# Attention 1 of a two-layer transformer kernel: folding the second key tile's probabilities into the first for the softmax sums

## Chip, cores and metric

The kernel runs on the 8 cores of one Trainium2 chip as a single launch. The metric is the device time of the slowest core in microseconds (us). The five engines of a core are named as the profile names them: PE (TensorE), PEld (its weight loads), DVE (VectorE), ACT (ScalarE), POOL (GpSimd) and SP (SyncE, which issues DMAs here).

## What is computed

Each core takes one of 8 batch elements, with 256 tokens (T) of 256 channels, through two layers. Layer 0 is an attention and a mixture of experts, layer 1 a differential attention (attention 1) and a gated feed-forward part; each part is preceded by a modulated layer norm. The change is in attention 1 alone:

```python
s1 = jnp.einsum('bhtd,bhsd->bhts', q1, k1) * scale + mask      # mask: causal
s2 = jnp.einsum('bhtd,bhsd->bhts', q2, k2) * scale + mask
a1 = jax.nn.softmax(s1, axis=-1)
a2 = jax.nn.softmax(s2, axis=-1)
diff = a1 - lam * a2
out = jnp.einsum('bhts,bhsd->bhtd', diff, v)
...
mean = jnp.mean(out, axis=(1, 3), keepdims=True)
var = jnp.var(out, axis=(1, 3), keepdims=True)
```

There are 16 query heads and 4 key and value heads. The sums that the change speaks of are the denominators of the two softmaxes.

## The kernel before

All tensors of a core stay in SBUF. Attention 1 is written out by engine, one function for each, and the engines meet at semaphores; nothing reorders the instructions of an engine's queue, so the order of the code is the order of the queue.

The 16 heads with 2 halves each make 32 softmaxes of 256 queries over 256 keys. They are worked in 8 **sets** (SETS) of 4 heads and one half. The probabilities lie with the keys on the partitions and the queries along the free axis. There are two key tiles of 128 keys. As the mask is causal, key tile 1 (what the page calls tile 2, the second one) matters only for queries 128 to 255. So a set has three **chunks** of 128x512 values (CHUNKS = 24, numbered m): chunk `a` is key tile 0 of heads 0 and 1 with all 256 queries, chunk `b` the same for heads 2 and 3, and chunk `c` key tile 1 of all four heads for the last 128 queries. Set 0 has them in the order a, b, c, every later set in the order c, a, b (`chunk_part`). The chunks lie in a ring of 8 slots (`c.probs`, PROB_SLOTS).

A chunk goes through these steps:

- PE, `keys(m)` (lines 1122 and 1125): scores of the chunk into a PSUM bank. The row maxima are already part of these scores: for them PE computes the scores once more with the queries on the partitions (`rows`, lines 1086 to 1094), DVE takes the maxima (lines 1291 and 1293), PE turns them (line 1102), ACT copies them out (line 1232) and SP places them by DMA as extra rows of the operands.
- ACT, `exps(m)` (line 1239): the exponential into the slot of the ring. From chunk 8 on it waits until the slot's last reader, the values' pass of an older set, is done (`o_done`).
- POOL, `cut(m)` (line 1396): an affine select that clears what the causal mask forbids. It touches 256 columns of a chunk a or b (a narrow cut, 128x256) and all 512 of a chunk c (a wide cut, 128x512). After the cuts of chunks 6, 9, 12 and 15 POOL also multiplies a quarter of the output weights by the gate (`gate_weights`, line 491).

When the three chunks of a set are cut, PE weighs them (`weigh`, line 1136): the sums' pass has a stationary tile of ones, the values' pass the values. Each pass has 4 matmuls of 256 columns (key tile 0) and 4 of 128 columns (key tile 1), one for each head; the stationary tile is 32 columns wide, so head j of the set works in column group j of the PE array and writes to PSUM partitions 32j to 32j+31. Sums and values of set n share the PSUM bank 2 + n % 2, in its two halves; the last set's sums go to bank 0.

ACT then takes the logarithm of the sums (`log_sums`, line 1245) and the exponential of its negative (`invert`, line 1250), DVE multiplies the values by it (`scale_set`, lines 1303 and 1305), adds the two halves of a group of 4 heads (`take_group`, line 1311) and collects statistics (line 1314, then line 1321). PE averages these over partitions (`means`, `variances`, line 1152), in three batches of groups, and projects (`project`, line 1169) after the last one.

The order by chunk is set by a few constants. In its step m, PE makes the keys of chunk m (from chunk 15 on those of chunk m + 1), the rows of twelve chunks ahead while there are any, and, where m = 3n + 4, sums and values of set n. ACT takes the logarithm of set n ahead of the exponential of chunk 3n + 6, and the inverse behind it. DVE scales set n in step 3n + 7. The last set's passes, the second averaging ahead of them and the last one behind stand after the loop.

Of the kernel before, what the change touches and what calls it, by code (L numbers as in the profile page):

```python
# [434 lines left out]
def pairs_of(ap):  # L435
    return ap.rearrange("p (j n) -> p j n", j=4)
# [57 lines left out]
def sums_bank(n, last):  # L494

    return 0 if n == last else 2 + n % 2
# [508 lines left out]
def attention1_parts(sb, sem, c):  # L1005
# [5 lines left out]
    o.heads_out = c.q_stack[1][:, 0:GROUPS * T].rearrange("p (f n) -> p f n", f=GROUPS)  # L1011
    o.gn_stats = sb("gn_stats", [P, GROUPS, 6], F32)
# [6 lines left out]
     o.wo_gated) = (  # L1019
        sem(f"a1_{n}") for n in ("scores_done", "max_done", "max_turned", "max_rows_ready",  # L1020
                                 "keyed_done", "exp_done", "cut_done", "sums_done", "o_done", "logged", "inverted",
                                 "scaled", "out_ready", "y_done", "x_added", "wo_gated"))
# [53 lines left out]
def attention1_tensor(pe, c, q, o, next_mo):  # L1076
# [63 lines left out]
    def sums(n):  # L1140
        pe.wait_ge(o.cut_done, 3 * (n + 1))

        wait_from_one(pe, o.scaled, n - 1)
        weigh(n, sums_bank(n, SETS - 1), T, lambda kt: c.ones[:, :], o.sums_done)

    def values(n):
        weigh(n, 2 + n % 2, 0, lambda kt: q.v[:, kt, n // 2, :], o.o_done)
# [34 lines left out]
    for m in range(CHUNKS):  # L1182
        if m < LATE:
            keys(m)
        if LATE <= m + 1 < CHUNKS:
            keys(m + 1)
        if m + ROWS_AHEAD1 < CHUNKS:
            rows(m + ROWS_AHEAD1)
        if turned_at(m) is not None:
            turn_maxima(turned_at(m))  # L1190
        n = set_at(m, WEIGH_AFTER)
        if n is not None:
            sums(n)
            values(n)
        if m == AVERAGE0:
            means(0)
        if m == VARIANCE0:
            variances(0)

    means(1)  # L1200
    sums(SETS - 1)
# [22 lines left out]
def attention1_scalar(a, c, o):  # L1224
# [9 lines left out]
    def exps(m):  # L1234
        a.wait_ge(o.keyed_done, m + 1)

        if m >= PROB_SLOTS:
            a.wait_ge(o.o_done, (m - PROB_SLOTS) // 3 + 1)
        a.activation(c.probs[:, m % PROB_SLOTS, :], ps[:, key_bank(m), :], ACT.Exp, scale=SCALE).then_inc(o.exp_done, 1)  # L1239

    def log_sums(n):
        a.wait_ge(o.sums_done if n == SETS - 1 else o.o_done, n + 1)

        wait_from_one(a, o.inverted, n)
        a.activation(c.log_sum[:], ps[:, sums_bank(n, SETS - 1), T:2 * T], ACT.Ln).then_inc(o.logged, 1)
# [140 lines left out]
def attention1_gpsimd(g_, c, o):  # L1386
# [11 lines left out]

    for m in range(CHUNKS):
        cut(m)  # L1400

        if m in GATED_AFTER:
            gate_weights(g_, c, o, GATED_AFTER.index(m), o.mo)
# [492 lines left out]
```

## Time and profile before

| | before |
|---|---|
| median of 3 runs | 191.6 us (191.44 to 191.78) |
| the profiled execution's own time | 190.94 us |
| its span, slowest core (first to last instruction) | 189.2 us (cores 188.6 to 189.2) |
| PE busy | 172.6 us (91%) |
| DVE busy | 120.5 us (64%) |
| ACT busy | 105.1 us (56%) |
| POOL busy | 93.6 us (49%) |
| chain that ended last, by engine | PE 68%, DVE 13%, ACT 6%, issue 5%, DMA 4% |
| granted clock of TensorE, mean of the cores | 0.994 to 1.000 |

The span runs from the first to the last instruction of the slowest core; 1.7 us of the profiled execution's own time lie around it. All positions below are microseconds from the start of the span on that core. The chunk loop of attention 1 runs from 128.0 to 156 us. A line of the trace is the line of the code that issued the instruction. An f32 matmul of the code is two records in the trace. Matmul records end later than their streaming does, since the array still drains; the next one has begun by then, so the length of a pass is best read from where the next one starts.

### The profile page before, as it was taken

Reading aid. Unit: us, or ns where it says so; the run is one execution under the profiler, and the core shown is the slowest. Engines: PE = TensorE matmul, PEld = TensorE weight load, DVE = VectorE, ACT = ScalarE, POOL = GpSimd, SP = SyncE. Lnnn points to the kernel's source line nnn. Section 1 sums busy time; section 2 is a strip of 40 time slices with the busy share of each in tenths; the row PEclk is TensorE's granted clock in tenths of the full one; section 3 lists DMA queues with packets and bytes.
Section 4 is the critical chain, followed back from the end, with each engine's and each line's share of the span. In section 5 each row is a group of like instructions: output and inputs, shape, how many; then the busy total and the mean of one; then the engine's idle time right before and its main releaser. Section 6 shows DMA issues by size and latency. Waiting matters only on the chain.

```text
span 189.2 us, 3899 instructions; the slowest of 8 cores (188.6 to 189.2 us)
## 1 busy us (share of the span) xinstructions
PE 172.6 (91%) x1379; PEld 138.6 (73%) x1379; DVE 120.5 (64%) x311; ACT 105.1 (56%) x229; POOL 93.6 (49%) x97
## 2 busy tenths in 40 slices
PE   7898799899899999999999997898999888999990
PEld 2547677557699999999997786564665555789980
DVE  5548897734767665544446899798653676646542
ACT  4228449991377666666665409816558872163330
POOL 8821992398009888778883047473465730000000
PEclk9999999999999999999999999999999999999999
DMA  4899441006202898989997000000000000000001
GB/s 134 210 311 320 155 151 68 0 5 166 83 3 82 175 276 247 234 248 271 271 254 227 3 0 0 0 6 2 1 5 1 4 0 5 0 0 0 3 0 57
DMA packets 9459, 18.83 MB, mean 100 GB/s; under 512 B 1440, under 2 KB 4288, under 8 KB 9440
## 3 DMA queue, kind: packets, MB, share of 16 engines
q1 hardware_dynamic: 9152, 18.24, 33.7%
q10 hardware_dynamic: 288, 0.34, 0.5%
q8 instruction: 11, 0.18, 0.4%
q14 instruction: 8, 0.07, 0.1%
HBM read 18.28 MB, written 0.26 MB: 98 GB/s over the span
## 4 chain that ended last, share of the span: by engine, by line
PE 68%; DVE 13%; ACT 6%; issue 5%; DMA 4%; SPq 1%; POOL 1%; DVEq 0%; ACTq 0%; POOLq 0%
PE ps L790 21%; PE ps L831 10%; PE ps L1136 5%; DMA wmod<-in_wmod 3%; PE ps L153 3%; PE ps L107 3%; PE ps L589 2%; PE ps L1125 2%; PE ps L296 2%; PE ps L1086 2%; PE ps L430 2%; PE ps L1169 2%; PE ps L577 2%; PE ps L565 2%; PE ps L820 1%
## 5 line engine op out<-in xcount | busy, mean ns | idle before, releaser
L730 POOL TENSOR_TENSOR w_lo<-w_raw,w_hi 128x768 fp32r<-128x768 f32 x30 | 55.3, 1850 | 27.6 <-ACT w_hi L722 19.2
L790 PE MATMUL ps<-q_rows,w_hi 128*128 128x256 f32 x240 | 44.5, 284 | 0.0
L790 PEld LDWEIGHTS ps<-q_rows,w_hi 128*128 128x128 f32 x240 | 37.4, 192 | 0.4 <-issue 0.4
L790 PE MATMUL ps<-q_rows,w_lo 128*128 128x256 f32 x120 | 33.7, 283 | 0.0
L831 PE MATMUL ps<-w_hi,q_rows 128*128 128x256 f32 x120 | 26.2, 285 | 0.5 <-DVE q_rows L875 0.5
L722 ACT ACTIVATE w_hi<-w_raw 128x768 fp32r<-128x768 f32 x24 | 20.0, 844 | 9.6 <-PE ps L831 9.6
L790 PEld LDWEIGHTS ps<-q_rows,w_lo 128*128 128x128 f32 x120 | 23.0, 192 | 0.0
L831 PEld LDWEIGHTS ps<-w_hi,q_rows 128*128 128x128 f32 x120 | 20.7, 191 | 0.9 <-DVE q_rows L875 0.9
L867 DVE TENSOR_TENSOR ps<-probs,ps 128x256 f32<-128x256 f32 x22 | 9.4, 429 | 18.5 <-PE ps L820 18.4
L107 PE MATMUL ps<-warm 128*128 128x512 bf16 x59 | 19.4, 417 | 1.3 <-DVE warm L1731 1.3
L1396 POOL TENSOR_SCALAR_AFFINE_SELECT probs<-probs 128x256 f32<-128x256 f32 (+1 forms) x24 | 11.7, 490 | 13.5 <-ACT probs L1239 13.3
L843 ACT ACTIVATE probs<-ps 128x256 f32<-128x256 f32 x30 | 11.5, 384 | 11.5 <-PE ps L790 11.4
L862 DVE TENSOR_TENSOR probs<-probs,ps 128x256 f32<-128x256 f32 x30 | 12.6, 420 | 8.0 <-ACT probs L843 6.3
L1239 ACT ACTIVATE probs<-ps 128x512 f32<-128x512 f32 x24 | 13.7, 584 | 6.1 <-PE ps L1125 5.4
L831 PE MATMUL ps<-w_lo,q_rows 128*128 128x256 f32 x60 | 17.0, 283 | 0.0
L1291 DVE TENSOR_REDUCE unit_maxima<-ps 128x2 f32<-128x512 f32 x16 | 10.4, 684 | 2.0 <-PE ps L1088 1.6
L831 PEld LDWEIGHTS ps<-w_lo,q_rows 128*128 128x128 f32 x60 | 11.5, 192 | 0.0
L669 DVE TENSOR_REDUCE maxima<-ps 128x2 f32<-128x512 f32 x16 | 9.9, 685 | 2.0 <-PE ps L540 1.9
L296 PE MATMUL ps<-w_attn,h 128*128 128x256 f32 (+2 forms) x48 | 10.9, 383 | 0.3 <-ACT h L260 0.3
L296 PEld LDWEIGHTS ps<-w_attn,h 128*128 128x128 f32 x48 | 7.9, 190 | 3.6 <-issue 1.9
L107 PEld LDWEIGHTS ps<-warm 128*128 128x128 bf16 x59 | 6.2, 108 | 5.9 <-issue 2.4
L639 ACT ACTIVATE probs<-ps 128x512 f32<-128x512 f32 x16 | 9.0, 601 | 1.3 <-PE ps L565 1.1
(176 smaller groups left out, 350.1 us busy)
## 6 DMA issues: line engine op xcount, KB each, us to landing
w_raw<-in_w_tiles SPq DMA_DIRECT2D x30, 384.0 KB, 5.2
wmod<-in_wmod SPq DMA_DIRECT2D x8, 256.0 KB, 5.7
w_attn<-in_w_attn SPq DMA_DIRECT2D x4, 320.0 KB, 6.0
w_attn<-in_w_attn SPq DMA_DIRECT2D x2, 512.0 KB, 9.6
wmod<-in_wmod SPq DMA_DIRECT2D x1, 1024.0 KB, 10.9
x_tokens<-in_x ACTq DMA_DIRECT2D x1, 256.0 KB, 3.2
w_attn<-in_w_attn SPq DMA_DIRECT2D x1, 256.0 KB, 8.5
q_rows<-max_rows SPq DMA_DIRECT2D x16, 2.0 KB
```

The source lines that it names most:

```text
L107: pe.matmul(c.ps[:, bank, :], c.warm[:, 0:P], c.warm[:, :], start=True, stop=True)
L296: mm = pe.matmul(c.ps[:, bank, at:at + hi - lo], c.h[:, k, t * P:(t + 1) * P], c.w_qkv[:, k, lo:hi], start=(k == 0), stop=(k == KD - 1))
L669: v.tensor_reduce(c.maxima[h // PER_GROUP][:, :, h:h + 1], ps[:, row0_bank(h), :].rearrange("p (q k) -> p q k", q=BT), AX.X, ALU.max).then ...
L722: eng.activation(w.hi[t % W_SLOTS][:], w.raw[:, t % RAW_SLOTS, :], ACT.Copy).then_inc(w.hi_done, 1)
L730: g.tensor_tensor(w.lo[t % W_SLOTS][:], w.raw[:, t % RAW_SLOTS, :], w.hi[t % W_SLOTS][:].bitcast(F32), ALU.subtract)\
L790: mm = pe.matmul(c.ps[:, up_bank(n), part * T:(part + 1) * T], a[:, at:at + P], b[:, k, :], start=(first and e == 0), stop=(last and e == ...
L831: mm = pe.matmul(c.ps[:, y_bank(t), 0:D], a[:, n % 2, t * P:(t + 1) * P], b[:, 2 * KD * P:], start=(n == m.first and e == 0), stop=(n == m ...
L843: a.activation(c.silu[:, n % 2, :], c.ps[:, up_bank(n), 0:T], ACT.Silu).then_inc(m.sems.silu_done, 1)
L862: v.tensor_tensor(c.act[:, n % 2, :], c.silu[:, n % 2, :], c.ps[:, up_bank(n), T:2 * T], ALU.mult)\
L1239: a.activation(c.probs[:, m % PROB_SLOTS, :], ps[:, key_bank(m), :], ACT.Exp, scale=SCALE).then_inc(o.exp_done, 1)
L1291: v.tensor_reduce(o.maxima[p][:, 1, i:4:2], by_half(bank), AX.X, ALU.max).then_inc(o.max_done, 1)
L1396: g_.affine_select(out=at, in_=at, compare_op=ALU.is_ge, fill=0.0, base=0, pattern=[[0, count], [1, P]], channel_multiplier=-1).then_inc(o ...
```

## The change

The sums of sets 0 to 6 no longer stream key tile 1 by itself. POOL adds chunk c to the last 128 queries of chunks a and b, two adds of 128x256 for a set (`fold`), into one of two buffers in a tile that is free at that time (`o.folded`, in `k_stack`). The sums' pass (`folded_sums`) then streams, for each head, the first 128 queries of key tile 0 and the 128 folded ones: 4 x 2 matmuls of 128 columns in place of 4 of 256 and 4 of 128. It stands in PE's step 3n + 5, one chunk behind the values, which stay in step 3n + 4. ACT's waits on `o_done` become waits on `sums_done`. The last set keeps its whole sums' pass. Chunks a and b themselves stay as they are, for the values.

```diff
+    o.folded = [c.k_stack[0][:, n * 4 * P:(n + 1) * 4 * P] for n in range(2)]
...
-    def sums(n):
+    def values(n):
         pe.wait_ge(o.cut_done, 3 * (n + 1))
 
         wait_from_one(pe, o.scaled, n - 1)
-        weigh(n, sums_bank(n, SETS - 1), T, lambda kt: c.ones[:, :], o.sums_done)
-
-    def values(n):
         weigh(n, 2 + n % 2, 0, lambda kt: q.v[:, kt, n // 2, :], o.o_done)
+
+    def folded_sums(n):
+        pe.wait_ge(o.folded_done, 2 * (n + 1))
+        for j in range(4):
+            for first, probs in ((0, prob_chunk(c, n, "ab"[j // 2])[:, (j % 2) * T:(j % 2) * T + P]),
+                                 (P, o.folded[n % 2][:, j * P:(j + 1) * P])):
+                mm = pe.matmul(ps[VT * j:VT * (j + 1), 2 + n % 2, T + first:T + first + P], c.ones[:, :], probs,
+                               start=True, stop=True, skip_group_check=True)
+        mm.then_inc(o.sums_done, 1)
+
+    def last_sums():
+        pe.wait_ge(o.cut_done, 3 * SETS)
+        weigh(SETS - 1, sums_bank(SETS - 1, SETS - 1), T, lambda kt: c.ones[:, :], o.sums_done)
...
         if n is not None:
-            sums(n)
             values(n)
+        n = set_at(m, WEIGH_AFTER + 1)
+        if n is not None and n < SETS - 1:
+            folded_sums(n)
...
         if m >= PROB_SLOTS:
-            a.wait_ge(o.o_done, (m - PROB_SLOTS) // 3 + 1)
+            a.wait_ge(o.sums_done, (m - PROB_SLOTS) // 3 + 1)
...
-        a.wait_ge(o.sums_done if n == SETS - 1 else o.o_done, n + 1)
+        a.wait_ge(o.sums_done, n + 1)
...
+    def fold(n, part):
+
+        g_.wait_ge(o.cut_done, 3 * n + 3 if part == "b" or n == 0 else 3 * n + 2)
+
+        wait_from_one(g_, o.sums_done, n - 1)
+        i = "ab".index(part)
+        g_.tensor_tensor(pairs_of(o.folded[n % 2])[:, 2 * i:2 * i + 2, :], by_half(prob_chunk(c, n, part))[:, :, P:T],
+                         pairs_of(prob_chunk(c, n, "c"))[:, 2 * i:2 * i + 2, :], ALU.add).then_inc(o.folded_done, 1)
+
     for m in range(CHUNKS):
         cut(m)
+        n, part = chunk_part(m)
+        if n < SETS - 1 and part == "b" and n > 0:
+            fold(n, "a")
+            fold(n, "b")
+        if n == 0 and part == "c":
+            fold(n, "a")
+            fold(n, "b")
 
         if m in GATED_AFTER:
             gate_weights(g_, c, o, GATED_AFTER.index(m), o.mo)
```

On POOL, in the middle of the loop, the queue of before has the cuts of sets 1 to 3 and the first gate multiplications like this (L1396 is a cut, 128x512 a wide and 128x2x128 a narrow one, L491 a gate):

```order
L1396 AFFINE_SELECT probs<-probs 128x512 x2
L1396 AFFINE_SELECT probs<-probs 128x2x128 x2
L1396 AFFINE_SELECT probs<-probs 128x512
L491 TENSOR_TENSOR w_attn<-w_attn,gate1a 128x256
L1396 AFFINE_SELECT probs<-probs 128x2x128 x2
```

and the changed one, from the same place on (L1409 is a cut, L1418 a fold, whose output lies in `k_stack`):

```order
L1409 AFFINE_SELECT probs<-probs 128x512
L1418 TENSOR_TENSOR k_stack<-probs 128x256 x2
L1409 AFFINE_SELECT probs<-probs 128x512
L1409 AFFINE_SELECT probs<-probs 128x2x128 x2
L1418 TENSOR_TENSOR k_stack<-probs 128x256 x2
L1409 AFFINE_SELECT probs<-probs 128x512
L491 TENSOR_TENSOR w_attn<-w_attn,gate1a 128x256
L1409 AFFINE_SELECT probs<-probs 128x2x128 x2
```

The two folds of a set now stand between its last cut and the first cut of the next set.

On PE, in steps 4 and 5 of the loop, the queue of before has the two passes of set 0 (L1136) and, behind them, the keys of chunk 5 (L1125), rows for the maxima (L1092, L1094), a turn (L1102) and the keys of chunk 6 (L1122):

```order
L1088 MATMUL ps<-mask_bf,ident_bf 128x2x128
L1136 MATMUL ps<-probs,ones 32x256 x4
L1136 MATMUL ps<-probs,ones 32x128 x4
L1136 MATMUL ps<-probs,values 32x256 x4
L1136 MATMUL ps<-probs,values 32x128 x4
L1125 MATMUL ps<-q_rows,k_pad 128x512
L1092 MATMUL ps<-k_pad,q_rows 128x256 x2
L1094 MATMUL ps<-mask_bf,ident_bf 128x512
L1102 MATMUL ps<-consts_t,unit_maxima 4x128 x2
L1122 MATMUL ps<-q_rows,k_pad 128x512
```

In the changed queue the values (L1137) stand alone there, and the sums (L1152, in this kernel the line of the folded pass) behind the turn:

```order
L1089 MATMUL ps<-mask_bf,ident_bf 128x2x128
L1137 MATMUL ps<-probs,values 32x256 x4
L1137 MATMUL ps<-probs,values 32x128 x4
L1126 MATMUL ps<-q_rows,k_pad 128x512
L1093 MATMUL ps<-k_pad,q_rows 128x256 x2
L1095 MATMUL ps<-mask_bf,ident_bf 128x512
L1103 MATMUL ps<-consts_t,unit_maxima 4x128 x2
L1152 MATMUL ps<-probs,ones 32x128
L1152 MATMUL ps<-k_stack,ones 32x128
```

The pair of L1152 stands there four times, once for each head and column group; so two matmuls of the same column group follow each other, where before the four groups took turns.

## Rows read from the trace of the kernel before

**Rows 1.** Windows by set: stretch, its length, each engine's busy time, clock, DMA.

```profile
132.38:136.11 3.73, 3.73 (x45) 2.28 (x44) 1.97 (x4) 2.01 (x6) 1.33 (x3) 1.00 0.00 1
...
146.23:149.07 2.84, 2.37 (x35) 1.40 (x35) 1.76 (x3) 2.31 (x6) 2.24 (x4) 1.00 0.00 1
```

The engines of these two rows stand in the order PE, PEld, DVE, ACT, POOL, each with its number of instructions.

**Rows 2.** The chain that ended last, 132 to 156 us: start, length, what.

```profile
132.45 1.44 PE ps L1136 x32
133.88 0.43 PE ps L1125
...
135.00 0.23 PE ps L1122
...
152.27 0.49 DVE q_stack L1305
...
154.61 1.48 PE ps L1136 x32
```

**Rows 3.** Timeline of PE: start, length, line, operation, shape, count, [idle before].

```profile
132.38 0.86 PE L1136 MATMUL ps<-probs,ones 128*32 128x256 f32 x16
133.05 0.83 PE L1136 MATMUL ps<-probs,values 128*32 128x256 f32 x16
...
141.28 0.50 PE L1125 MATMUL ps<-q_rows,k_pad 128*128 128x512 f32 x1
...
154.25 0.35 PE L1152 MATMUL ps<-row_moments,consts_t 128*128 128x1 f32 x2 [0.34 <-DVE row_moments L1321]
154.54 0.86 PE L1136 MATMUL ps<-probs,ones 128*32 128x256 f32 x16
```

**Rows 4.** Windows from 132.37 us, line 1136 alone: records begun (x).

```profile
132.37:132.40 0.03, 0.02 (x4) 1.00 0.00 0
132.37:132.60 0.23, 0.22 (x4) 1.00 0.00 0
132.37:132.65 0.28, 0.27 (x8) 1.00 0.00 0
```

**Rows 5.** Timeline of POOL, before the loop and in it.

```profile
117.12 1.43 POOL L395 TENSOR_TENSOR q_stack<-roped,q_stack 128x256 fp32r<-128x256 f32 x2
...
142.58 0.41 POOL L1396 TENSOR_SCALAR_AFFINE_SELECT probs<-probs 128x256 f32<-128x256 f32 x1 [0.84 <-ACT probs L1239]
143.79 0.64 POOL L1396 TENSOR_SCALAR_AFFINE_SELECT probs<-probs 128x512 f32<-128x512 f32 x1 [0.80 <-ACT probs L1239]
144.39 0.73 POOL L491 TENSOR_TENSOR w_attn<-w_attn,gate1a 128x256 f32<-128x256 f32 x1
145.07 0.41 POOL L1396 TENSOR_SCALAR_AFFINE_SELECT probs<-probs 128x256 f32<-128x256 f32 x1
...
147.37 0.73 POOL L491 TENSOR_TENSOR w_attn<-w_attn,gate1a 128x256 f32<-128x256 f32 x1
148.05 0.95 POOL L1396 TENSOR_SCALAR_AFFINE_SELECT probs<-probs 128x256 f32<-128x256 f32 x2
149.48 0.63 POOL L1396 TENSOR_SCALAR_AFFINE_SELECT probs<-probs 128x512 f32<-128x512 f32 x1 [0.47 <-ACT probs L1239]
...
152.03 0.64 POOL L1396 TENSOR_SCALAR_AFFINE_SELECT probs<-probs 128x512 f32<-128x512 f32 x1 [0.87 <-ACT probs L1239]
153.21 0.89 POOL L1396 TENSOR_SCALAR_AFFINE_SELECT probs<-probs 128x256 f32<-128x256 f32 x2 [0.55 <-ACT probs L1239]
```

**Rows 6.** Timeline of ACT, around the logarithm of set 5.

```profile
150.65 0.39 ACT L1245 ACTIVATE roped<-ps 128x256 f32<-128x256 f32 x1
151.27 0.60 ACT L1239 ACTIVATE probs<-ps 128x512 f32<-128x512 f32 x1 [0.23 <-PE ps L1122]
151.76 0.41 ACT L1250 ACTIVATE roped<-roped 128x256 f32<-128x256 f32 x1
```

**Rows 7.** Timeline of DVE: two of the four adds of halves.

```profile
142.89 0.42 DVE L1311 TENSOR_TENSOR q_stack<-q_stack 128x256 f32<-128x256 f32 x1
...
147.53 0.85 DVE L1311 TENSOR_TENSOR q_stack<-q_stack 128x256 f32<-128x256 f32 x1
```

More of the change, by code:

```diff
@@ L1018, in attention1_parts @@
      o.cut_done, o.sums_done, o.o_done, o.logged, o.inverted, o.scaled, o.out_ready, o.y_done, o.x_added,
-     o.wo_gated) = (
+     o.wo_gated, o.folded_done) = (
         sem(f"a1_{n}") for n in ("scores_done", "max_done", "max_turned", "max_rows_ready",
                                  "keyed_done", "exp_done", "cut_done", "sums_done", "o_done", "logged", "inverted",
-                                 "scaled", "out_ready", "y_done", "x_added", "wo_gated"))
+                                 "scaled", "out_ready", "y_done", "x_added", "wo_gated", "folded_done"))
     o.max_in = [sem(f"a1_max_in{j}") for j in range(MAX_SLOTS)]
@@ L1200, in attention1_tensor @@
     means(1)
-    sums(SETS - 1)
+    last_sums()
     values(SETS - 1)
```

## The prediction

> **What bounds the kernel now.** I write c(n), a(n), b(n) for the three chunks of set n; from set 1 on they run in this order, and b(n) is the last one that set n waits for. I read the windows by set, then the chain of waits, then the timelines of PE, GpSimd (POOL), DVE and ACT. In the windows, look at PE's busy time against the stretch: 3.73 of 3.73 us in the stretch of set 0, but 2.37 of 2.84 us in that of set 4, where POOL is busy 2.24 us [rows 1]. So the early sets are bound by PE's own work, and in the late ones PE waits. The chain says the same: PE alone at first, and at 152.27 us DVE's scaling of set 5 (L1305) [rows 2], whose statistics PE awaits for 0.34 us before the averaging matmul (L1152) at 154.25 us; the last set's sums start right behind it, at 154.54 us [rows 3]. The chain then goes through those sums [rows 2] to the projection and the end, so I count a shift of their start, 154.54 us, as the shift of the whole.
>
> **The change, part by part.**
>
> *Columns.* The sums' pass of set 0 starts at 132.38 us and the values' pass at 133.05 us [rows 3]: 0.67 us for 384 columns in each of the four column groups. The new pass has 256: 0.67 x 256/384 = 0.45 us, 0.22 us less.
>
> *A second visit to the 32-column layout.* In the chain the two passes of a set take 1.44 us, of which 2 x 0.67 = 1.34 us is streaming: 0.10 us to get in. The key matmul behind them takes 0.43 us, an undisturbed one 0.23 us [rows 2]: 0.20 us to get out. The folded pass stands alone and pays these 0.30 us again. Per set that PE bounds, 0.30 - 0.22 = 0.08 us more: about 0.2 us over sets 0 to 2. In the later sets PE's idle time takes it (0.47 us in set 4's stretch [rows 1]), so the columns that the change saves are worth nothing by themselves.
>
> *Four groups side by side.* The 0.45 us hold if the column groups run abreast as now. Of the sums' pass of set 0, four records have begun by 132.40 us, still four by 132.60 us, eight by 132.65 us [rows 4]. The program has eight f32 matmuls there, and the trace sixteen records, so each is two in a row on its group; four begin together all the same, so PE reaches past a waiting one to the next groups. In the new order each group has four records in a row instead of two, and I take it that PE reaches past those too. The Trainium skill (TensorE: Matmul & The Clock Gate, Part 3, the mechanism) says that matmuls are strictly first in, first out, with no reordering; these counts don't bear that out. If it held for the longer rows, the pass would run its groups one after another; that is rival 2.
>
> *The move.* What stands right behind the values is reached 0.67 us sooner, less 0.08 us for each folded pass already made. The keys of b(3) (L1125 at 141.28 us [rows 3]) come 0.67 - 2 x 0.08 = 0.51 us sooner, and so does its cut, which waited for ACT: 142.58 to 142.07 us [rows 5].
>
> *The folds on GpSimd.* There are 14, in the same queue as the cuts, and the four gate multiplications of sets 2 to 5 stay in it. No row shows a fold. Below, 0.41 us bounds it, a narrow cut, which has as many elements and one input; above, I take 0.90 us: 0.73 and the 0.17 us by which the pair of cuts at 148.05 us is stretched (0.95 us, where 0.37 and 0.41 us would do). I take the rows of the same size and operands: the gate multiplication (L491) has 0.73 us, and two of L395 take 1.43 us [rows 5]. An instruction in a full queue starts 0.04 us or so before the last one ends: 143.79, 144.39, 145.07 us make 0.60 us for a wide cut and 0.68 us for a gate [rows 5]. A fold is then 0.69 us, a narrow cut 0.37 us. A set takes POOL 0.60 + 0.68 + 2 x 0.37 + 2 x 0.69 = 3.40 us with a gate and 2.72 us without. Set 4's stretch in the rows of before has 2.84 us [rows 1], and POOL's idle times ahead of the wide cuts (0.80, 0.47, 0.87 us [rows 5]) are smaller than two folds. So from b(3) on POOL never waits, and the walk is:
> b(3) at 142.07, its folds at 142.44 and 143.13, c(4) at 143.82 us (143.79 before); c(5) 3.40 us on, at 147.22; c(6) at 150.62 (149.48 before); c(7) 2.72 us on, at 153.34 (152.03 before); b(7) ends 0.60 + 0.37 + 0.41 us on, at 154.72 (154.10 before: 153.21 and the pair's 0.89) [rows 5]. With PE right behind, the last sums start near 154.75 us, 0.2 us late.
> The Trainium skill (GPSIMD Engine Reference, 3.1, elementwise) gives 4497 ns for a two-input add of 2048 elements; an eighth of it is an estimate of 0.56 us for a fold, and with 0.17 us less for each of six folds the loss worked out below would be gone. The rows at hand show 0.73 us for such an instruction, and I go by them.
>
> *The reciprocals, one chunk later.* The logarithm of set n now waits for the folded pass. For set 5 the second fold ends where c(6) starts, at 150.66 us; the pass starts right behind, streams 0.45 us and ends some 0.2 us after that (the values' records end 0.83 us after they began, though they stream 0.67 us [rows 3]): the logarithm starts near 151.4 instead of 150.65 us [rows 6]. Behind it in ACT's queue stands the exponential of chunk 21, which began at 151.27 us after 0.23 us of waiting for its keys [rows 6]; now it starts at 151.4 + 0.39 - 0.1 = 151.7 us (an instruction there starts 0.1 us before the last one ends), 0.4 us late, and with it the inverse, DVE's scaling, the statistics and the averaging matmul for which PE waited already. So the last sums start 0.4 us late by this way, later than by the cuts.
>
> *Both engines on SBUF at once.* DVE's add of the two halves (L1311, two inputs) takes 0.42 us alone and 0.85 us beside POOL's gate of 147.37 us [rows 5, 7]. That of group 2 stands on the way to the averaging matmul, and now falls near 153.2 us (152.27 and 0.4 us, and the scaling's 0.49 us [rows 2]), into the last fold and the cut of c(7). Between 0 and 0.43 us; 0.2 us, as only part of it is covered.
>
> *What costs nothing.* The exponentials wait for the sums instead of the values before they reuse one of 8 slots: chunk 20 needs set 4's folded pass, whose folds end before c(5), at 147.2 us, and its own cut comes at 151.6 us. A fold waits for the sums of two sets before. PE's wait for the folds holds up the keys of the chunk after next, for which POOL has no time before its own backlog is done. If that backlog weren't there, each of these would be late by a part of a fold, 0.7 us at most.
>
> *Sum.* The later of 0.2 and 0.4 us counts, so 0.4 us, and 0.2 us: **+0.6 us**. The profiled execution has 190.94 us, of which 189.2 us is the span: 191.5 us for it. The median of the runs, 191.6 us, is 0.66 us above the profiled one; with the same +0.6 us it becomes **192.2 us**. With a fold of 0.90 us the eight folds of sets 3 to 6 take 8 x 0.17 = 1.4 us more on POOL's full stretch: up to 193.6 us.
>
> **Rivals.**
> 1. *Not slower: the folds fit into POOL's gaps.* The place is the same queue, the point is the length of a fold. The 0.4 us of the reciprocals hangs on the folds of sets 3 to 5, six of them: it is gone at 0.73 - 0.4/6 = 0.66 us. Towards the lower bound, 0.41 us, PE's shorter way from cut to keys shows: some 0.2 us of the 0.51 us by which the keys come sooner, the rest lost in ACT's queue; 191.4 us, and 191.0 us at best. For it: a narrow cut is that short, and POOL has idle time before the wide cuts [rows 5]. Against: three instructions of the right size agree within 0.03 us. The figure that the Trainium skill has for an add, named above, falls on this side.
> 2. *The folded pass runs its column groups not abreast.* With two at a time it takes 0.90 us, 0.45 us more, in sets 0 to 2 where nothing hides it: 0.9 to 1.35 us by the time POOL's full stretch begins, so 193.1 to 193.6 us; one at a time 1.8 us, 1.35 us more per set, 195 us and above. The first-in, first-out rule of the Trainium skill named above would make it so. For it: four records of a group in a row instead of two. Against: the counts [rows 4].
> 3. *No difference.* What is late is caught up, or the change doesn't do in time what it says in columns: the 0.22 us saved and the 0.30 us paid cancel, and the end of the stage keeps PE's 0.34 us of idleness. 191.6 us.
>
> **How the numbers follow.** The forecast, POOL full and the reciprocals late, has a chance of 0.62, with a range of its own of 191.7 to 193.0 us; rival 1 has 0.15, rival 2 0.12, rival 3 0.11. About 0.2% (0.38 us) is what a measurement of this kernel can tell from no change. Slower by more: three quarters of the forecast (0.46) and rival 2, 0.58. Within: 0.15 of the forecast, half of rival 1, most of rival 3, 0.32. Faster: the rest, 0.10. The range goes from 191.2 us (rival 1 without its best end) to 193.6 us (rival 2 with two groups at a time); it leaves out the serial half of rival 2, the best end of rival 1 and a little of the forecast, about 1 in 10.
>
> **What would show it.** Right: two POOL adds per set at 0.7 to 0.75 us; POOL without idle time ahead of the wide cuts of sets 4 to 7; the wide cut of set 6 near 150.6 and that of set 7 near 153.3 us; a folded pass of 0.45 us with 4 records begun at once; PE idle ahead of the last averaging or the last sums; the last sums near 155.1 us. Wrong: a fold under 0.66 us, idle time of POOL ahead of the wide cuts of sets 5 to 7 (rival 1), or a folded pass of 0.9 us and more (rival 2). The place where I am least sure is the half-covered contention and the two ways that end within 0.2 us of each other.

## The result, and the profile after

The changed kernel takes 193.51 us, the median of four runs (193.20 to 193.57), against 191.6 us before. The ratio is 1.0087, with a 95% interval of 1.0074 to 1.0100: 1.4 to 1.9 us slower, where 0.6 us was forecast. The range of the prediction holds it, near its upper end.

| | before | after |
|---|---|---|
| median | 191.6 us | 193.51 us |
| profiled execution | 190.94 us | 193.57 us |
| its span, slowest core | 189.2 us | 191.8 us |
| first cut (its start in the span) | 129.35 us | 130.38 us |
| last set's sums, counted from the first cut | 25.19 us | 26.78 us |
| end of the span, counted from the first cut | 59.85 us | 61.45 us |

The two spans differ by 2.6 us, and 1.03 us of that lies ahead of the first cut, before any line of the change has run. On the eight cores of the profiled run of before the first cut starts between 129.00 and 129.35 us, on those of after between 129.34 and 130.38 us, and the page shows the slowest core, which entered last. So from here on I count times **from the start of the first cut**: 129.35 us of the span before, 130.38 us after. What then remains is +1.59 us at the last sums and +1.59 us at the end. These 1.59 us are all made in this stage, and nothing behind it gives any back. The eight cores of a run agree on them: the last sums start 25.14 to 25.22 us behind a core's own first cut before, and 26.75 to 26.78 us after.

Windows of the profile after, for the same two stretches as in [rows 1], from one set's pass to the next set's (length, PE, PEld, DVE, ACT, POOL, granted clock, DMA share, GB/s):

```profile
133.41:137.28 3.87, 3.87 (x45) 2.20 (x44) 1.98 (x4) 2.52 (x7) 3.86 (x8) 1.00 0.01 2
147.32:150.93 3.61, 2.58 (x36) 1.30 (x36) 1.58 (x5) 2.52 (x7) 3.61 (x7) 1.00 0.03 6
```

Set 0 still keeps PE busy without a gap, for 3.87 us instead of 3.73. In set 4's stretch, which grew from 2.84 to 3.61 us, PE is busy for 2.58 us and POOL for all of 3.61: GpSimd has become the engine that never waits. The page's row for the adds, and their timeline with the cuts around them:

```profile
L1418 POOL TENSOR_TENSOR k_stack<-probs 128x256 f32<-128x256 f32 x14 | 10.2, 746 | 0.1
```

```profile
130.38 0.41 POOL L1409 TENSOR_SCALAR_AFFINE_SELECT probs<-probs 128x256 f32<-128x256 f32 x1 [2.98 <-ACT probs L1252]
...
143.24 0.41 POOL L1409 TENSOR_SCALAR_AFFINE_SELECT probs<-probs 128x256 f32<-128x256 f32 x1 [0.42 <-ACT probs L1252]
143.61 1.64 POOL L1418 TENSOR_TENSOR k_stack<-probs 128x256 f32<-128x256 f32 x2
145.21 0.63 POOL L1409 TENSOR_SCALAR_AFFINE_SELECT probs<-probs 128x512 f32<-128x512 f32 x1
...
147.23 1.42 POOL L1418 TENSOR_TENSOR k_stack<-probs 128x256 f32<-128x256 f32 x2
148.60 0.85 POOL L1409 TENSOR_SCALAR_AFFINE_SELECT probs<-probs 128x512 f32<-128x512 f32 x1
...
152.22 1.34 POOL L1409 TENSOR_SCALAR_AFFINE_SELECT probs<-probs 128x512 f32<-128x512 f32 x3
153.54 1.42 POOL L1418 TENSOR_TENSOR k_stack<-probs 128x256 f32<-128x256 f32 x2
154.93 1.17 POOL L1409 TENSOR_SCALAR_AFFINE_SELECT probs<-probs 128x512 f32<-128x512 f32 x2
```

The idle times ahead of the wide cuts (0.80, 0.47 and 0.87 us in [rows 5]) are gone. A pair of adds takes 1.42 us, but that of set 3 (143.61 us) 1.64, and the wide cut of 148.60 us 0.85 instead of 0.63. PE's timeline, with a folded pass among keys and the end of the stage:

```profile
135.00 0.38 PE L1103 MATMUL ps<-consts_t,unit_maxima 128*4 128x128 f32 x2
135.31 0.45 PE L1152 MATMUL ps<-probs,ones 128*32 128x128 f32 x8
135.55 0.42 PE L1152 MATMUL ps<-k_stack,ones 128*32 128x128 f32 x8
135.91 0.50 PE L1123 MATMUL ps<-q_rows,k_pad 128*128 128x512 f32 x1
...
156.88 0.35 PE L1163 MATMUL ps<-row_moments,consts_t 128*128 128x1 f32 x2 [1.20 <-DVE row_moments L1334]
157.16 0.86 PE L1137 MATMUL ps<-probs,ones 128*32 128x256 f32 x16
```

The second half of the folded pass begins 0.24 us after the first, and the next key matmul 0.60 us after the pass began. Windows of PE with this pass alone (L1152) count the records begun (x):

```profile
135.30:135.36 0.06, 0.05 (x4) 1.00 0.00 0
135.30:135.52 0.22, 0.21 (x8) 1.00 0.00 0
135.30:135.80 0.50, 0.49 (x16) 1.00 0.00 0
```

Four records begin together, and the eight of the first halves begin ahead of those of the folded halves, although the program has the two halves in turn. At the end PE is idle for 1.20 us ahead of the averaging matmul, where it was 0.34 us [rows 3], and the last sums start right behind that. So what ended last is again the way through the reciprocals and DVE. ACT's timeline shows the logarithm of set 5 (L1258), the exponential of chunk 21 and the inverse, DVE's the scaling (L1318), the add of halves (L1324) and the statistics:

```profile
153.12 0.38 ACT L1258 ACTIVATE roped<-ps 128x256 f32<-128x256 f32 x1 [0.98 <-PE ps L1152]
153.41 0.59 ACT L1252 ACTIVATE probs<-ps 128x512 f32<-128x512 f32 x1
153.88 0.42 ACT L1263 ACTIVATE roped<-roped 128x256 f32<-128x256 f32 x1
```

```profile
143.55 0.41 DVE L1324 TENSOR_TENSOR q_stack<-q_stack 128x256 f32<-128x256 f32 x1
...
148.54 0.42 DVE L1324 TENSOR_TENSOR q_stack<-q_stack 128x256 f32<-128x256 f32 x1
...
154.40 0.48 DVE L1318 SCALAR_TENSOR_TENSOR q_stack<-ps,neg_lam,roped 128x256 f32<-128x256 f32 x1 [1.18 <-issue]
154.92 0.91 DVE L1324 TENSOR_TENSOR q_stack<-q_stack 128x256 f32<-128x256 f32 x1
155.97 0.43 DVE L1327 BATCH_NORM_STATS2 gn_stats<-q_stack 128x6 f32<-128x256 f32 x1
156.55 0.18 DVE L1334 BATCH_NORM_AGGREGATE row_moments<-gn_stats 128x2 f32<-128x6 f32 x1
```

The logarithm starts at 22.75 us from the first cut (21.30 before), the add at 24.54 us (23.44 before) and takes 0.91 us instead of 0.42. That add, the pair of folds of set 3 (with DVE's add of 143.55 us) and the wide cut of 148.60 us (with that of 148.54 us) are the same thing three times: a DVE add of two operands in SBUF beside GpSimd, and each time one of the two that meet is longer, the other not.

### The profile page after: what moved, and what is told of

Read it like the earlier page. It is cut to its first block, busy times and chain, and to the rows that moved or that the text cites. A ratio compares the mean times of both kernels' runs of the same rounds, so it can differ in the third digit from the quotient of the medians.

```text
span 191.8 us, 3923 instructions; the slowest of 8 cores (190.9 to 191.8 us)
## 1 busy us (share of the span) xinstructions
PE 173.6 (91%) x1379; PEld 138.1 (72%) x1379; DVE 121.3 (63%) x311; ACT 105.9 (55%) x229; POOL 103.3 (54%) x111
## 4 chain that ended last, share of the span: by engine, by line
PE 65%; DVE 13%; ACT 6%; issue 5%; DMA 4%; POOL 3%; SPq 0%; DVEq 0%; POOLq 0%; ACTq 0%
PE ps L790 21%; PE ps L831 10%; PE ps L153 4%; DMA wmod<-in_wmod 3%; PE ps L107 3%; PE ps L1137 2%; PE ps L589 2%; PE ps L296 2%; PE ps L1087 2%; PE ps L430 2%; PE ps L1180 2%; PE ps L577 2%; PE ps L565 1%; PE ps L820 1%; DVE maxima L669 1%
## 5 line engine op out<-in xcount | busy, mean ns | idle before, releaser
L107 PE MATMUL ps<-warm 128*128 128x512 bf16 x59 | 20.1, 431 | 1.3 <-DVE warm L1760 1.3
L1252 ACT ACTIVATE probs<-ps 128x512 f32<-128x512 f32 x24 | 13.9, 594 | 3.4 <-PE ps L1126 3.4
L1409 POOL TENSOR_SCALAR_AFFINE_SELECT probs<-probs 128x256 f32<-128x256 f32 (+1 forms) x24 | 11.6, 497 | 5.0 <-ACT probs L1252 5.0
L1418 POOL TENSOR_TENSOR k_stack<-probs 128x256 f32<-128x256 f32 x14 | 10.2, 746 | 0.1
```

Of the source, the lines that this page charges most:

```text
L107: pe.matmul(c.ps[:, bank, :], c.warm[:, 0:P], c.warm[:, :], start=True, stop=True)
L1409: g_.affine_select(out=at, in_=at, compare_op=ALU.is_ge, fill=0.0, base=0, pattern=[[0, count], [1, P]], channel_multiplier=-1).then_inc(o ...
```

## The experiments

Twelve kernels were run. Each differs from the changed kernel by the diff shown, unless the text names another base. The ratios are to runs of the kernel before on the same chip. "Last sums" are against before's 25.19 us from the first cut, "wide cut of set 7" against 22.68 us.

| kernel | median us | ratio to before, 95% | last sums | wide cut of set 7 |
|---|---|---|---|---|
| the change | 193.51 | 1.0087 [1.0074, 1.0100] | +1.59 | +1.87 |
| adds_unread | 193.06 | 1.0075 [1.0061, 1.0089] | +1.32 | +2.17 |
| late_sums | 193.50 | 1.0088 [1.0071, 1.0105] | +1.60 | +1.61 |
| gates_first | 192.64 | 1.0057 [1.0032, 1.0082] | +0.67 | +0.94 |
| before_gates_first | 191.84 | 1.0005 [0.9996, 1.0014] | -0.02 | -0.02 |
| means_behind | 193.68 | 1.0110 [1.0091, 1.0128] | +0.92 | +1.83 |
| one_visit | 196.71 | 1.0274 [1.0250, 1.0297] | +4.86 | +2.86 |
| one_visit_gates | 194.91 | 1.0190 [1.0167, 1.0214] | +3.78 | +2.17 |
| one_visit_early_fold | 192.55 | 1.0040 [1.0024, 1.0056] | +0.87 | +1.13 |
| late_sums_late_log | 194.53 | 1.0152 [1.0131, 1.0173] | +2.29 | +0.53 |
| vector_folds | 192.27 | 1.0042 [1.0018, 1.0065] | +1.29 | +1.30 |
| vector_one_visit | 194.12 | 1.0133 [1.0117, 1.0149] | +3.40 | +3.40 |
| three_sets | 191.03 | 0.9981 [0.9969, 0.9993] | -0.27 | -0.27 |

**The change in two halves.** Theory: GpSimd's queue makes the loss. Rival: it is the pass that stands one chunk late, with its logarithm. `adds_unread` keeps the adds and gives PE and ACT the order of before; nothing reads the sums of pairs.

```diff
+        if n < SETS - 1:
+            weigh(n, 2 + n % 2, T, lambda kt: c.ones[:, :], o.sums_done)
         weigh(n, 2 + n % 2, 0, lambda kt: q.v[:, kt, n // 2, :], o.o_done)
...
-        n = set_at(m, WEIGH_AFTER + 1)
-        if n is not None and n < SETS - 1:
-            folded_sums(n)
...
-            a.wait_ge(o.sums_done, (m - PROB_SLOTS) // 3 + 1)
+            a.wait_ge(o.o_done, (m - PROB_SLOTS) // 3 + 1)
+            a.wait_ge(o.folded_done, 2 * ((m - PROB_SLOTS) // 3 + 1))
...
-        a.wait_ge(o.sums_done, n + 1)
+        a.wait_ge(o.sums_done if n == SETS - 1 else o.o_done, n + 1)
```

> The 14 adds stay on POOL, but nothing reads them: PE has the passes of the kernel before, whole sums and values together, and ACT waits as before (and, before it reuses a slot, for the adds that read it). Theory (POOL's queue): POOL is as full as in the changed kernel, the last narrow cut comes 0.8 to 1.4 us late and the time with it: 192.4 to 193.0 us. Rival (the second visit, or the later reciprocals, cost the time): no loss beyond 0.3 us.

The adds alone cost nearly as much as the whole change: +1.32 us at the last sums, a little more in time than the theory said. `late_sums` is the other half: no adds, and the whole sums (384 columns) one chunk behind the values.

```diff
     def folded_sums(n):
-        pe.wait_ge(o.folded_done, 2 * (n + 1))
...
+        weigh(n, 2 + n % 2, T, lambda kt: c.ones[:, :], o.sums_done)
...
-            fold(n, "a")
-            fold(n, "b")
```

> No adds at all: the whole sums' pass, 384 columns, stands alone one chunk behind the values. Theory (POOL's queue): the second visit costs about 0.3 us in each of the sets 0 to 2, which PE bounds, and little later, where cuts no longer wait behind sums: 191.6 to 192.5 us. Rival (the second visit, 0.3 us in each of seven sets, and the later reciprocals): 193.2 us and above.

Here the theory fell and the rival's band (193.2 us and above) holds: the late pass alone costs the same +1.60 us, with nothing added to GpSimd's queue. Early sets take 4.07 us instead of 3.73 (0.34 us for the second visit), and ACT's timeline shows two waits of a logarithm (L1252 here) for the sums:

```profile
150.78 0.38 ACT L1252 ACTIVATE roped<-ps 128x256 f32<-128x256 f32 x1 [1.11 <-PE ps L1137]
151.06 0.59 ACT L1246 ACTIVATE probs<-ps 128x512 f32<-128x512 f32 x1
...
153.67 0.38 ACT L1252 ACTIVATE roped<-ps 128x256 f32<-128x256 f32 x1 [0.74 <-PE ps L1137]
```

Behind each stands an exponential that is held up with it, and behind that a wide cut. In the changed kernel the same wait exists (0.98 us ahead of the logarithm of set 5), but GpSimd is busy with folds at that time and the cut would not start sooner. The two causes cover each other, and their prices don't add.

**What GpSimd's backlog is worth.** `gates_first` moves the four gate multiplications ahead of the first cut; `before_gates_first` does the same to the kernel before.

```diff
+    for f in range(GROUPS):
+        gate_weights(g_, c, o, f, o.mo)
     for m in range(CHUNKS):
         cut(m)
...
-        if m in GATED_AFTER:
-            gate_weights(g_, c, o, GATED_AFTER.index(m), o.mo)
```

> The changed kernel with the four gate multiplications moved ahead of POOL's first cut, where POOL idles for 3.0 us; nothing else differs. Theory (POOL's queue is full from set 3 on): 0.68 us less for each of the sets 2 to 5, the wide cuts of sets 6 and 7 come 1 us and more earlier, and of the changed kernel's loss of 1.8 us at most 0.6 us is left: 191.7 to 192.3 us where the kernel before has 191.6. Rival (the second visit to the 32-column layout costs the time): nothing changes, 193.3 to 193.7 us. Rival (the wait for the folded pass in ACT's queue, whatever POOL does): about 1 us of the loss stays, 192.5 to 193 us.

> The kernel before with the same move of the gate multiplications, as a control. Theory: POOL has idle time ahead of the wide cuts in the kernel before, so no change, within 0.3 us of 191.6 us. If this is faster by as much as the run above, that one shows nothing of the folds.

The control says that the gates cost nothing while GpSimd has idle time. In the changed kernel they cost 0.92 us at the last sums, and the ratio falls from 1.0087 to 1.0057 without them, so GpSimd's queue is one bound. The time, 192.64 us, is above the theory's band and in that of the second rival, the wait for the folded pass in ACT's queue; the timelines of PE and ACT show it:

```profile
152.45 0.45 PE L1152 MATMUL ps<-probs,ones 128*32 128x128 f32 x8
152.69 0.42 PE L1152 MATMUL ps<-k_stack,ones 128*32 128x128 f32 x8
...
156.54 0.35 PE L1163 MATMUL ps<-row_moments,consts_t 128*128 128x1 f32 x2 [1.19 <-DVE row_moments L1334]
```

```profile
153.21 0.38 ACT L1258 ACTIVATE roped<-ps 128x256 f32<-128x256 f32 x1 [0.54 <-PE ps L1152]
```

The first cut is at 130.96 us here. The folds of set 5 end at 20.66 us from it; the folded pass starts at 21.49 us, as it stands one chunk late in PE's own order, and the logarithm at 22.25 us (21.30 before). The averaging matmul still ends last, 1.19 us of idle PE ahead of it.

**Which wait ends last.** `means_behind` moves the averaging of group 2 behind the last set's two passes.

```diff
-    means(1)
     last_sums()
     values(SETS - 1)
+    means(1)
     variances(1)
```

> The changed kernel with the second averaging matmul (of set 5's statistics) moved behind the last set's two passes on PE, so that the last sums wait for nothing but their cut. Theory (two ways end the stage: the cuts 0.9 us late, and the late logarithm of set 5 with the statistics behind it, 1.6 us late): the last sums start about 0.65 us sooner and the loss goes from 1.8 to about 1.2 us, 192.6 to 193.1 us. Rival (POOL's full queue alone): no gain, 193.3 to 193.7 us.

The last sums start 0.67 us sooner than in the change, at 26.11 us: that is where the cuts alone would put them, +0.92 us. But the time is no better than the change's, 193.68 us, so the theory missed. On the slowest core the end of the span comes at 62.12 us, 0.67 us later than the change's; by the median of the eight cores it is 0.33 us later. DVE has the spread of group 2 ahead of the last two scalings, and it now waits for the moved matmul: the scaling of set 6 starts at 28.30 us (27.35 in the change), that of set 7, 0.32 us late, at 28.95 (28.63). My rule that the shift of the last sums is the shift of the whole holds only while the order behind them stays.

**The saving without the second visit.** `one_visit` puts the folded pass right behind its own set's values; `one_visit_gates` moves the gates ahead as well; `one_visit_early_fold` also makes the first add of a set ahead of the set's last cut.

```diff
             values(n)
-        n = set_at(m, WEIGH_AFTER + 1)
-        if n is not None and n < SETS - 1:
-            folded_sums(n)
+            if n < SETS - 1:
+                folded_sums(n)
```

> The changed kernel with the folded pass directly behind the values of its own set, in one visit to the 32-column layout; the gate multiplications stay among the cuts. Theory: 0.2 us less instead of 0.1 us more in each of the sets 0 to 2, but POOL is as full as before the move, and PE now waits for the two folds with nothing between: the last cut still comes 0.6 to 1.2 us late, 192.2 to 193.2 us. Rival (the second visit is the whole cost): 190.6 to 191.4 us.

> As one_visit, and the gate multiplications ahead of POOL's first cut. Theory: both causes are gone, the columns and the early logarithm count; what stays is PE's wait for the folds in the late sets, 0.3 us each: 191.0 to 191.8 us. Rival (the adds themselves disturb, wherever they stand): 192.3 us and above.

```diff
-        if n < SETS - 1 and part == "b" and n > 0:
-            fold(n, "a")
-            fold(n, "b")
+        if n < SETS - 1 and part != "c" and n > 0:
+            fold(n, part)
```

> As one_visit_gates, and the fold of chunk a between the cuts of a and b instead of behind both, so that only one fold, 0.73 us, lies between the last cut and the folded pass. Theory: 0.1 to 0.5 us less than one_visit_gates, 190.7 to 191.5 us, faster than the kernel before. Rival: the fold ahead of it delays the cut of chunk b by up to 0.7 us in the late sets, no gain over one_visit_gates.

The theory missed in all three; only the second time lies in its rival's band. In the first two PE waits for the adds of set 0 (0.3 us) and of sets 3 to 5 (0.5 to 0.7 us each), and in the late sets its clock falls. Windows of `one_visit`, core 5:

```profile
152.00:154.00 2.00, 1.47 (x31) 0.94 (x23) 0.05 (x1) 0.68 (x2) 2.00 (x5) 1.00 0.00 0
154.00:156.00 2.00, 0.63 (x3) 0.38 (x3) 1.97 (x6) 0.98 (x3) 2.00 (x4) 0.80 0.00 0
156.00:158.00 2.00, 2.00 (x11) 0.94 (x15) 1.68 (x7) 1.55 (x4) 0.50 (x2) 0.50 0.00 0
```

PE was busy for 0.63 of the 2 us in which the granted clock fell, and for the 2 us behind that it ran at the lower of its two levels, 1.2 GHz. So these two times, and their last sums in the table, hold a cost of the clock. On the cores whose clock stayed at 1.00 in this stage the last sums are still 2.97 to 2.99 us late (three cores of `one_visit`) and 2.27 to 2.29 us (two of `one_visit_gates`), so the theory missed without that cost too. In the third, the values of set 3 start 6.58 us behind those of set 1, against 6.93 us between the same places before: 0.17 us saved per set. Set 0, which PE leaves only after its folds, loses 0.3 us first, and in the late sets GpSimd is full again: 3.21 us from the wide cut of set 5 to that of set 6, against 2.71 us before.

**The logarithm's place.** `late_sums_late_log` is `late_sums` with the logarithm one place later in ACT's queue.

```diff
-WEIGH_AFTER, LOG_BEFORE, SCALE_AFTER, TAKE_AFTER = 4, 6, 7, 8
+WEIGH_AFTER, LOG_BEFORE, SCALE_AFTER, TAKE_AFTER = 4, 7, 7, 8
```

> The version with whole sums, no adds and the sums' pass one chunk late took 193.5 us; here the logarithm of set n stands one place later in ACT's queue, behind the exponential of chunk 3n+6, whose keys are ready before the sums. Theory (in ACT's queue the later logarithm holds up the exponential, the cuts of sets 6 and 7 come late for that): the wide cut of set 7, 24.29 us behind the first cut with the late sums and 22.68 before, comes back to about 23.3; only the 0.34 us of a second visit in each of sets 0 to 2 and the late statistics stay, 192.4 to 193.0 us. Rival (PE's queue alone, the late pass ahead of the keys, sets the pace of the late sets): the wide cut stays near 24.3 and the time at 193.3 us or more.

The mechanism showed, the time went the other way. ACT's timeline:

```profile
149.49 0.60 ACT L1246 ACTIVATE probs<-ps 128x512 f32<-128x512 f32 x1 [0.69 <-PE ps L1123]
150.31 0.38 ACT L1252 ACTIVATE roped<-ps 128x256 f32<-128x256 f32 x1 [0.22 <-PE ps L1137]
...
153.89 0.37 ACT L1252 ACTIVATE roped<-ps 128x256 f32<-128x256 f32 x1
```

The exponential of chunk 18 (149.49 us) starts 19.56 us from the first cut instead of 20.64, and the wide cut of set 7 at 23.21 instead of 24.29, as the theory had it. But the logarithm of set 5 falls to 23.95 us (23.25 in `late_sums`), and the averaging matmul with it, to 27.20 us (26.51); PE is idle for 1.68 us ahead of that, and on this core the granted clock is 0.53 from 158 to 160 us. The logarithm is late in either place: ahead it holds up the cuts, behind it holds up the statistics.

**The adds on DVE.** `vector_folds` makes the 14 adds on DVE, ahead of the reduction of maxima of the same chunk; `vector_one_visit` also has the folded pass right behind the values.

```diff
+    def fold(n, part):
+        i = "ab".index(part)
+        v.wait_ge(o.cut_done, 3 if n == 0 else 3 * n + 1)
+        v.wait_ge(o.exp_done, 3 * n + 2 + i)
+        wait_from_one(v, o.sums_done, n - 1)
+        v.tensor_tensor(pairs_of(o.folded[n % 2])[:, 2 * i:2 * i + 2, :], ...
...
     for m in range(CHUNKS):
+        n = set_at(m, WEIGH_AFTER)
+        if n is not None and n < SETS - 1:
+            fold(n, "a")
+            fold(n, "b")
...
```

> The change with its 14 adds on DVE instead of GpSimd, ahead of the reduction of maxima that falls to the same chunk; the folded pass one chunk late as in the change. GpSimd's queue is that of before. Theory (GpSimd's queue and the later logarithm each cost by themselves; taking one away leaves the other): a period of 3.87 us in sets 0 to 2 as in the change, folds of 0.42 us, and 192.4 to 193.0 us. First rival (only GpSimd's work hurts): 191.6 to 192.0 us. Second rival (DVE has no room either, the maxima come late): periods above 4.0 us and 193.3 us or more.

> As the version with the adds on DVE, but with the folded pass right behind the same set's values. Nothing is left of the second visit, of the later logarithm or of GpSimd's adds, so this shows what the saved columns are worth. Theory: each of sets 0 to 2 takes 0.22 us less than before, 3.51 us, as the adds (two of 0.42 us) end while the values stream; 0.66 us sooner into the late sets, of which 0.2 to 0.6 us reach the last sums: 191.0 to 191.5 us. Rival (PE waits for the adds, or the maxima come late behind them on DVE): a period of 3.7 us or more, and 191.8 us or more; with the granted clock below 0.95 on some cores, 193 us or more.

`vector_folds` has the period of the change, 3.87 us, and folds of 0.41 to 0.95 us, and its last sums are still 1.29 us late: with the adds gone from GpSimd's queue, the pass is still late (that of set 5 waits 0.20 us for DVE's adds), and PE idles for 1.01 us ahead of the averaging. Its time, 192.27 us, lies 0.13 us under the theory's band. It is better than its last sums say: its output lands 1.8 to 2.2 us after it was issued, against 2.3 to 2.6 us in the change, and from the last add of halves to the end its cores take 31.2 to 31.6 us, those of the change 32.1 to 32.5, those of before 31.9 to 32.5; why is open. In `vector_one_visit` the rival came true. PE's timeline at set 0:

```profile
132.72 0.86 PE L1137 MATMUL ps<-probs,values 128*32 128x256 f32 x16
134.16 0.45 PE L1152 MATMUL ps<-probs,ones 128*32 128x128 f32 x8 [0.59 <-DVE k_stack L1374]
```

The period is 4.3 us in sets 0 and 1: two adds in a row take 1.19 to 1.27 us there, the values 0.67, so PE waits 0.5 to 0.6 us per set for what saves it 0.22.

**Only where there is room.** `three_sets` is `one_visit_early_fold` with the folded pass in sets 1 to 3 alone, and whole sums in the others.

```diff
+FOLDED = (1, 2, 3)
...
     def folded_sums(n):
+        if n not in FOLDED:
+            weigh(n, 2 + n % 2, T, lambda kt: c.ones[:, :], o.sums_done)
+            return
-        pe.wait_ge(o.folded_done, 2 * (n + 1))
+        pe.wait_ge(o.folded_done, 2 * FOLDED.index(n) + 2)
...
-        if n < SETS - 1 and part != "c" and n > 0:
+        if n in FOLDED and part != "c":
             fold(n, part)
-        if n == 0 and part == "c":
-            fold(n, "a")
-            fold(n, "b")
```

> Only sets 1 to 3, which PE bounds and in which GpSimd has room, are folded; the folded pass stands right behind the same set's values, the first add ahead of the last cut, the four gate multiplications ahead of the first cut; set 0 and sets 4 to 7 have their whole sums as before, behind the values. In the version that folds all sets this way, the values of set 3 started 6.58 us behind those of set 1, where 6.93 us lie between the same places before: 0.17 us saved per set. Theory (what a set saves while PE bounds is passed on where GpSimd's queue is not full): the values of set 3 start 0.2 to 0.4 us sooner, and the last sums 0.1 to 0.4 us sooner than before's 25.19 us behind the first cut: 191.2 to 191.6 us, which is within what a measurement can tell from no change or just past it. Rival (the late sets are paced by GpSimd, ACT and the statistics by themselves): the last sums within 0.1 us of before or later, 191.6 to 192.0 us.

191.03 us, beside 191.35 us for the kernel before on the same chip: 0.1 to 0.6 us faster than before by the interval, and the only version that beats both kernels. Both shifts of the theory hold, 0.34 us at the values of set 3 and 0.27 us at the last sums; the time lies 0.17 us under its band. Timelines of PE and of GpSimd:

```profile
136.53 0.86 PE L1138 MATMUL ps<-probs,values 128*32 128x256 f32 x16
137.21 0.44 PE L1156 MATMUL ps<-probs,ones 128*32 128x128 f32 x8
137.42 0.44 PE L1156 MATMUL ps<-k_stack,ones 128*32 128x128 f32 x8
...
154.41 0.35 PE L1167 MATMUL ps<-row_moments,consts_t 128*128 128x1 f32 x2 [0.34 <-DVE row_moments L1337]
154.69 0.86 PE L1138 MATMUL ps<-probs,ones 128*32 128x256 f32 x16
```

```profile
142.66 0.41 POOL L1412 TENSOR_SCALAR_AFFINE_SELECT probs<-probs 128x256 f32<-128x256 f32 x1 [0.36 <-ACT probs L1255]
143.14 0.83 POOL L1421 TENSOR_TENSOR k_stack<-probs 128x256 f32<-128x256 f32 x1
143.93 1.11 POOL L1412 TENSOR_SCALAR_AFFINE_SELECT probs<-probs 128x512 f32<-128x512 f32 x2
```

The folded pass follows the values without a gap in sets 1 and 2 (in set 3 it begins 0.24 us later than that), GpSimd waits for ACT ahead of the last cut of a set, and PE's idle time ahead of the averaging is 0.34 us as before. The values of set 3 start 0.34 us sooner than the sums did there before, and 0.27 us of it reach the last sums, whose pass is 24.92 us from this core's first cut at 129.77 us. The gain begins with the folded sets: set 0, which has its whole sums here but behind its values, leaves the start of set 1 where it was, 6.76 us from the first cut in both kernels. A version with this order and without any fold was not run.

## Why the prediction was right in sign and too small

*The range.* That the stated range holds 193.51 us is luck. The forecast's own range ended at 193.0 us; what carried the stated one to 193.6 us was rival 2, which the trace refutes, and a fold of 0.90 us, which one fold of 14 came to.

*Columns, second visit, four groups abreast.* The folded pass streams in some 0.45 us, and rival 2 is refuted: four records begin together, and the next key matmul begins 0.60 us after the pass, where the rival has 0.90 us or more for the pass alone. The first-in, first-out rule of the Trainium skill (TensorE: Matmul & The Clock Gate, Part 3, the mechanism) would have made it slow; the trace doesn't agree with it for these column groups, as records of a later head begin ahead of the folded half of an earlier one. The balance of a PE-bound set is +0.14 us (3.87 against 3.73 us) where I had +0.08, so b(3) starts 0.37 us sooner instead of 0.51.

*The folds.* Right in length: median 730 ns, 13 of 14 within 720 to 740, as the rows of the gates said. The estimate of 0.56 us from the figure of the Trainium skill (GPSIMD Engine Reference, 3.1, elementwise) was too low. Rival 1 is refuted with that, and by GpSimd's lack of idle time. Rival 3 is refuted by the time.

*The walk of GpSimd.* From c(4) on it runs without a gap, as forecast, but it is late everywhere: by the first cut's count c(4) 14.83 us (14.47 forecast), c(5) 18.23 (17.87), c(6) 21.84 (21.27), c(7) 24.55 (23.99), the end of b(7) 26.08 (25.37). Of these 0.71 us, 0.14 come with b(3), and three instructions are stretched: the first fold of set 3 by 0.22 us (0.95 us), the wide cut c(5) by 0.22 (0.85 us), the narrow cut a(7) by 0.18 (0.59 us), beside the DVE adds of 143.55, 148.54 and 154.92 us. Together they are 0.05 us more than the whole. In the sum I had put contention on DVE's side alone, once; GpSimd paid it too.

*The reciprocals.* The logarithm of set 5 starts at 22.75 us (forecast 22.05), because the folds in front of it end 0.57 us later than walked, and the pass and the logarithm behind them start 0.13 us later than that. Then *both engines on SBUF at once*: the add of group 2 was fully covered, 0.91 us, so 0.49 us instead of 0.2. The averaging matmul starts at 26.50 us, 1.59 us later than before's 24.91, where 0.6 us was forecast. This is the step that failed: the sum's two terms, 0.4 and 0.2 us, were the right terms on the right path, and measured 1.10 and 0.49 us. The cuts' way, forecast at 0.2 us, would have given 0.92 (`means_behind`), so that the order of the two ways was right too.

*What costs nothing* was wrong in one place. I let the late logarithm wait for the late folds only, and took PE's idle time as cover for the second visit. `late_sums` has no fold, and the late pass alone costs as much as the whole change. In the changed kernel GpSimd's lateness covers this price, and in my walk it did the same, so I never counted it. `late_sums` says too that taking the folds away would not have given the time back. `adds_unread` and `late_sums` show each cause alone at 1.3 and 1.6 us of the last sums, together 1.59. How much each would keep if the contention alone were taken away was not tried.

## What to carry to other kernels

Before work is moved to an engine with idle time, walk that engine's queue through the stage where it has the least, and wherever a DVE instruction with two operands in SBUF can meet an instruction of GpSimd, allow for 0.2 to 0.5 us on one side or the other. A result that comes one step later takes its whole consumer queue with it: look at what stands behind the waiting instruction, and expect causes that cover one another, so that undoing one gives little back. Where the saving is real, in the sets that PE bounds, make it only there: by the last sums, three sets out of eight gained 0.3 us where seven lost 1.6.

## What the runs showed of the hardware

When a DVE add of two SBUF operands meets GpSimd, the add runs at its own length and GpSimd's instruction, begun behind it, takes 0.22 us more (fold 0.95 against 0.73, wide cut 0.85 against 0.63). Or the wide cut runs at its own length and the add takes 0.49 us more (0.91 against 0.42), and then the narrow cut begun during it 0.18 us (0.59 against 0.41). The Trainium skill (SBUF — State Buffer, SBUF: two separate sides) says that the pair of ports is an exclusive lock, which the first to start gets while the other waits; the trace agrees in who pays in the first two meetings, but not in how much: some 0.35 us of the add were left when the fold and the wide cut began, and each lost 0.22 us. In the third the starts are 0.01 us apart, too near to tell who was first.

A core that enters a stage late carries that to its end (the cores' first cuts are up to 1.0 us apart in the changed kernel and 2.1 us in `gates_first`), and the page shows the slowest core: compare two profiles from a mark in front of the change. And a wait of PE can cost twice: in `one_visit`, PE of core 5 waited 1.37 us for DVE and then ran at half the clock from 156 to 162 us. All eight cores waited 1.37 or 1.38 us there; five fell to half the clock behind it, three kept the full clock, and what sets them apart isn't shown.
